# A fused graph network on one core: the node stage in groups of four chunks, and prefix rows asked for in the node stage

## The chip, the cores and the metric

The kernel is one program on one NeuronCore of a Trainium2 chip. Its time is the device time of the whole program in microseconds, launched once; it was run three times, and once more under the hardware profiler. Engine names in the profile: PE is TensorE (PEld its weight loads), DVE is VectorE, ACT is ScalarE, POOL is GpSimd, SP is SyncE, which here only starts transfers.

## The reference

Four graph layers run one after another on 3125 nodes of 64 features and 100,000 edges sorted by destination, each followed by a sum with its input and a normalisation over the features. The change touches the first layer's second half and the start of the second layer.

The first layer sends every edge through three small products (the message), then reduces the messages of each node and applies three more products:

```python
s = jax.ops.segment_sum(h, col, num_segments=n)
agg_mean = s / jnp.maximum(cnt, 1.0)
agg_max = jax.ops.segment_max(h, col, num_segments=n)
o = jnp.concatenate([x, agg_mean, agg_max, u[batch]], axis=1)
o = jnp.maximum(o @ W4 + b4, 0.0)
o = jnp.maximum(o @ W5 + b5, 0.0)
return o @ W6 + b6
```

`W4` is 160x32, `W5` 32x32, `W6` 32x64; `batch` is all zero, so `u` adds the same 32 numbers to every node. Then `x = layernorm(x + o)`. The second layer is four attention convolutions over the edges. The kernel computes them densely: a softmax over all 3125 sources of score plus the logarithm of the number of edges between the two nodes.

## The kernel before

Nodes lie in 25 chunks of 128 partitions (`NC`); seven groups hold four chunks each (`GROUPS`, the last has one). The program is a row of phases; each has its own tiles and semaphores and ends with `clear_and_free_semaphores` and a barrier of all engines (lines 103 and 104). Within a phase every engine runs its own list of instructions in the order written, and waits on semaphores that count up. `Steps.do` waits for its own instruction before the next on the same engine, `Steps.mark` doesn't.

**Message stage** (`message_phase`, prefix `ms`). 50 blocks of 4 x 512 edges. SyncE loads the stage's weights in 24 small transfers (lines 459 and 460) and then for every block the first rows, the edge attributes and the sorted destinations (466 to 469). VectorE turns destinations into a mask (582) and spreads a row over its edges (585); `stage` (551) copies the next block's source indices, for which GpSimd's 16 gathers of that block wait (523). TensorE adds the gathered rows (675) and makes the products, ScalarE the activations, VectorE running sums and maxima along the edges (596, 598), which ScalarE stores to the table `runs`. Meanwhile the edges are counted into the table `prefix`: its rows are running counts by source, so that two rows of it subtracted give a node's number of edges to every source.

**Node stage** (`node_phase`, prefix `nd`, lines 767 to 885). GpSimd gathers for each chunk the row of `runs` at each node's last edge (814), 25 gathers. Edges are cut in four quarters, so a node whose edges cross a quarter's end needs three more rows (`edge_rows`, masked by `across`). VectorE waits for all 25 gathers, then works on all chunks at once: five instructions for each of three quarters (835 to 840), and the mean and maximum into `cat` (841, 842), 128 features a node with `x`. TensorE turns `cat` chunk by chunk (857), VectorE copies it out of PSUM (844), and three products follow, each over all nodes before the next begins (865, 865, 874), with ScalarE's activations between (881, 884): features on 32 partitions, nodes along the free axis. Bias and ones enter the last product as a 33rd row. VectorE adds `x` (849) and normalises (752 to 760), with one root on ScalarE (766). The stage's eight weight loads stand on SyncE's queue in the stage itself (800 to 807).

**First convolution** (`conv_phase` with `l == 0`, prefix `c0`; the trace writes `c`). It needs for each chunk the logarithm of the edge counts: GpSimd gathers two rows of `prefix` a node (991 into `logs`, three buffers; 995 into `before`, two), VectorE subtracts (1006), ScalarE takes the logarithm in two halves (1012), VectorE makes finite what had no edge (1018), and SyncE stores it for the later convolutions (957). The prologue flips the features (1261, copies 1399 and 1532), makes keys (1297), queries (1269), values (1286), and the scores of chunks 0 and 1 (1309, 1312). VectorE's peaks (1100) add score and logarithm and take the row maximum. VectorE does subtractions 0 to 2 and four evening passes before the first peak:

```python
if l == 0:
    for c in range(3):
        sm.vector_counts(dve, c)
    for c in range(2):
        for hf in range(2):
            sm.vector_logs(dve, c, hf)
```

Then comes the loop over the chunks, whose first instruction on TensorE turns the exponentials (1025).

## Time and profile before

| | |
|---|---|
| three runs, median (lowest to highest) | 4136.4 us (4128.84 to 4138.24) |
| profiled execution, its own time | 4134.32 us |
| span of the profile, first to last instruction | 4132.5 us |
| busy: TensorE, VectorE, ScalarE, GpSimd | 68%, 72%, 31%, 47% of the span |
| mean granted TensorE clock | 0.816 of full |
| node stage | 1204 to 1310.6 us |
| first convolution's prologue | 1310.6 to 1382.6 us |

Times in the trace count from the first instruction. Busy shares are averages over stages that have different limits, so the two stages are read by themselves, from timelines and windows.

### The profile page before, as it was taken

What the parts mean: (1) busy time and instruction counts of PE and PEld (TensorE: products, weight loads), DVE (VectorE), ACT (ScalarE), POOL (GpSimd) and SP (SyncE); (2) the same over time, 40 slices, a digit from 0 to 9 for tenths busy, and PEclk for the clock granted to TensorE, in tenths of its full rate; (3) what the DMA queues carried; (4) which work ended last, traced back from release to release, by engine and by line L of the source; (5) the groups of instructions that cost most, each with busy time, mean ns of one, the idle gap of its engine ahead of it and who ended that gap; (6) DMA issues with size and microseconds to landing.
All of it is one profiled execution on the core that took longest, in us unless ns stands there. A gap on an engine that the chain in (4) does not pass through costs nothing. (4 is left out here: it accounts for less than half of the span.)

```text
span 4132.5 us, 61567 instructions
## 1 busy us (share of the span) xinstructions
PE 2815.5 (68%) x19315; PEld 2045.5 (49%) x19315; DVE 2993.9 (72%) x5272; ACT 1274.8 (31%) x2116; POOL 1959.6 (47%) x2041
## 2 busy tenths in 40 slices
PE   1365555655534777899999999716676667776397
PEld 1243333433312444566666666415566656666265
DVE  8477777787524799867677677436878777787897
ACT  0111111111111576645455455201111111111386
POOL 6677777777750144200100011077777777771300
PEclk9867777787655799999999999756778878787698
DMA  5367766676622688544344244054656565662253
GB/s 203 85 157 175 175 171 171 159 174 169 156 57 97 252 323 307 207 173 152 113 156 155 109 156 155 1 92 79 120 110 120 113 118 110 120 120 56 92 202 117
DMA packets 735930, 596.91 MB, mean 144 GB/s; under 512 B 484833, under 2 KB 675102, under 8 KB 712278
## 3 DMA queue, kind: packets, MB, share of 16 engines
q1 hardware_dynamic: 462404, 389.89, 33.4%
q0 software_dynamic: 62080, 138.85, 12.2%
q10 hardware_dynamic: 211282, 66.03, 6.6%
q8 instruction: 97, 1.59, 0.2%
q14 instruction: 67, 0.55, 0.0%
HBM read 393.96 MB, written 200.61 MB: 144 GB/s over the span
## 5 line engine op out<-in xcount | busy, mean ns | idle before, releaser
L523 POOL DMA_INDIRECT ms_got_s<-table_src,ms_st_src x782 | 798.1, 1021 | 249.0 <-issue 238.2
L1822 POOL DMA_INDIRECT sh_got_s<-sheaf_src,sh_st_src x782 | 773.5, 989 | 243.3 <-issue 237.7
L1043 PE MATMUL c_pa<-c_esT,c_v 128*64 128x128 f32 (+1 forms) x5000 | 400.9, 287 | 79.1 <-DVE c_esT L1114 61.6
L1100 DVE CUSTOM_DVE_ANT_0 c_xs<-c_pa,c_logs 128x1024 f32<-128x1024 f32 (+1 forms) x400 | 379.7, 967 | 85.1 <-PE c_pa L1312 46.0
L2004 PE MATMUL sh_pin<-ident,sh_term 128*128 128x128 f32 x3200 | 414.7, 297 | 26.3 <-DVEq L1920 26.3
L2004 PEld LDWEIGHTS sh_pin<-ident,sh_term 128*128 128x128 f32 x3200 | 412.1, 214 | 28.3 <-DVEq L1920 28.3
L1233 POOL TENSOR_SCALAR c_variance<-c_moments 128x1 f32<-128x1 f32 x100 | 76.5, 765 | 684.3 <-DVE c_moments L1467 684.1
L1043 PEld LDWEIGHTS c_pa<-c_esT,c_v 128*64 128x64 f32 (+1 forms) x5000 | 277.8, 138 | 219.1 <-issue 119.2
L1025 PE MATMUL c_pa<-ident,c_xs 128*128 128x128 f32 x2500 | 375.6, 290 | 3.7 <-DVE c_res L1421 2.9
L1309 PE MATMUL c_pa<-c_kT,c_q_st 64*128 64x512 f32 (+1 forms) x800 | 342.9, 544 | 31.4 <-DVE c_peaks L1100 30.3
L653 PE MATMUL ms_pc<-ms_hot_l,ms_hot_x 128*125 128x256 bf16 (+1 forms) x1408 | 208.1, 309 | 199.0 <-DVE ms_hot_l L557 198.5
L653 PEld LDWEIGHTS ms_pc<-ms_hot_l,ms_hot_x 128*125 128x125 bf16 x1408 | 171.4, 179 | 328.1 <-issue 327.9
L1312 PE MATMUL c_pa<-c_kT,c_q_st 64*128 64x512 f32 x600 | 324.5, 643 | 0.0
L1025 PEld LDWEIGHTS c_pa<-ident,c_xs 128*128 128x128 f32 x2500 | 281.8, 145 | 75.2 <-issue 74.4
L1070 ACT ACTIVATE c_xs<-c_xs,c_neg 128x1536 f32<-128x1536 f32 x200 | 317.8, 1589 | 0.5
L574 DVE TENSOR_TENSOR ms_sums<-ms_pc,ms_sums 125x256 f32<-125x256 f32 x704 | 297.8, 423 | 27.7 <-DVE ms_run_max L598 9.6
L1064 ACT ACTIVATE c_esT<-c_pa 128x512 f32<-128x512 f32 (+1 forms) x400 | 204.0, 514 | 316.9 <-PE c_pa L1025 316.1
L1114 DVE COPY c_esT<-c_pa 128x512 f32<-128x512 f32 x300 | 206.3, 688 | 116.5 <-PE c_pa L1025 111.8
L2020 PE MATMUL sh_pout<-ident,sh_run 128*128 128x128 f32 x400 | 85.5, 353 | 234.3 <-ACT sh_out_t L2083 234.3
L1915 DVE TENSOR_TENSOR sh_term<-sh_got_s,sh_pin 128x2048 f32<-128x2048 f32 x104 | 230.9, 2282 | 0.9
L1309 PEld LDWEIGHTS c_pa<-c_kT,c_q_st 64*128 64x128 f32 x800 | 134.6, 191 | 169.8 <-issue 139.8
L1935 DVE TENSOR_TENSOR_SCAN sh_run<-sh_cont,sh_run,sh_pin 128x512 f32<-128x512 f32 x100 | 128.0, 1280 | 105.7 <-PE sh_pin L2004 101.9
(377 smaller groups left out, 5114.9 us busy)
## 6 DMA issues: line engine op xcount, KB each, us to landing
c_logs<-logs SPq DMA_DIRECT2D x75, 1562.5 KB, 6.4
prefix<-ms_sums SPq DMA_DIRECT2D x44, 1792.0 KB
logs<-c_logs SPq DMA_DIRECT2D x25, 1562.5 KB, 9.7
at_logs<-logs SPq DMA_DIRECT2D x25, 1562.5 KB
...
sh_cont<-cont SPq DMA_DIRECT2D x100, 256.0 KB
sums<-sh_out_t ACTq DMA_DIRECT2D x100, 256.0 KB
...
```

Source lines behind the costliest of these rows:

```text
L523: pool.indirect_dma_start(got_s[u][:, i, q, :], None, dram["table_src"], bass.IndirectOffsetOnAxis(st_src[u][:, i, q:q + 1].bitcast(U32), ...
L574: dve.tensor_tensor(sums[u][:, at:at + 2, :], pc[j % 4][0:ND5 * HI, 2 * g:2 * g + 2, :], base.to_broadcast([ND5 * HI, 2, LOW]), ALU.add).t ...
L653: ins = pe.matmul(pc[j % 4][0:ND5 * HI, i:end, :], hot_x[k % 2][:, 4 * h + i, 0:ND5 * HI], hot_l[k % 2][:, 4 * h + i, :].rearrange("p (o n ...
L1025: ins = pe.transpose(self.pa[0:m, 4 + g % 3, P * j:P * j + P], self.xs[i % self.ring][:, P * k:P * k + m], ident)
L1043: ins = pe.matmul(self.pa[lo:lo + F, 7, 0:P], self.v[0:m, k, :], self.esT[0:m, k, :], start=(k < 2), stop=(k >= NC - 2), tile_position=(0, ...
L1070: act.activation(part, part, ACT.Exp, bias=self.neg[i % self.unroll][:, 0:1], accum_out=self.parts[:, ds(c * 2 + h, 1)]).then_inc(self.exp ...
L1100: dve.tensor_tensor_reduce(xs[:, lo:lo + m], scores(b, lo, m), logs[:, lo:lo + m], 1.0, -3e38, ALU.add, ALU.max, self.peaks[:, b:b + 1]).t ...
L1309: ins = pe.matmul(pa[:, 2 * (b % 2), 0:min(m, SW)], q[0:F, :], kT[0:F, lo:lo + min(m, SW)], start=True, stop=True, tile_position=(0, 0))
L1312: ins = pe.matmul(pa[:, 2 * (b % 2) + 1, 0:m - SW], q[F:P, :], kT[F:P, lo + SW:lo + m], start=True, stop=True, tile_position=(F, 0))
L1822: pool.indirect_dma_start(got_s[r][:, 4 * i + k, :], None, dram["sheaf_src"], bass.IndirectOffsetOnAxis(st_src[u][:, i, k:k + 1].bitcast(U ...
L1915: s.mark(dve.tensor_tensor(terms[k][:, :, :].rearrange("p t (a h) -> p t a h", a=4), got_s[r][:, :, 2 * H16 + H16 * b:2 * H16 + H16 * (b + ...
L2004: ins = pe.matmul(pin[j % 2][:, P * (i % 4):P * (i % 4) + P], term[:, 4 * i + 2 * k:4 * i + 2 * k + 2, :].rearrange("p t f -> p (t f)"), k ...
```

## The change

The node stage is written anew. `load_node_weights` makes 23 small loads at the head of SyncE's list in the message stage, with `W5`, `W6` and the biases four times over on four groups of 32 partitions. VectorE builds `wide5` and `wide6`, block-diagonal weights for four chunks, and combines the three masked edge rows into `rest` before it waits for any gather. Then everything goes by groups of four chunks: a wait for that group's gathers, the join, four transposes, four products by `w4` into four groups of 32 rows of a PSUM bank, one product each by `wide5` and `wide6`; the sum with `x` and the bias are two more products into the same bank; the normalisation is by groups too, with squares and roots on ScalarE. Steps of different groups are interleaved by the loops at the end of each engine's list.

The gathers of prefix rows for chunks 0 and 1, and the first of chunk 2, move to the end of GpSimd's list in the node stage. Their tiles and semaphores belong to a new phase `lg` around node stage and first convolution, which adds one phase end. In the convolution the subtractions, logarithms and evening passes of chunks 1 and 2 are spread over the prologue. The core of the diff (what only passes names along is left out):

```diff
...
         def _(sp):
+            load_node_weights(sp, io, keep["node"], weighted)
...
+def load_node_weights(sp, io, w, weighted):
+
+    sp.dma_start(w["w4"][:, :], io["L0_gnn_W4"][0:P, :]).then_inc(weighted, 16)
...
+    for k in range(4):
+        lo = M * k
+        sp.dma_start(w["w4u"][:, lo:lo + M], io["L0_gnn_W4"][P:P + M, :]).then_inc(weighted, 16)
+        sp.dma_start(w["w5"][lo:lo + M, :], io["L0_gnn_W5"]).then_inc(weighted, 16)
+        sp.dma_start(w["w6"][lo:lo + M, :], io["L0_gnn_W6"]).then_inc(weighted, 16)
+        sp.dma_start(w["b4"][lo:lo + M, :], column(io["L0_gnn_b4"])).then_inc(weighted, 16)
+        sp.dma_start(w["b5"][lo:lo + M, :], column(io["L0_gnn_b5"])).then_inc(weighted, 16)
...
+        rest, part = ph.sb("rest", [P, NC, 2 * M]), ph.sb("part", [P, NC, 2 * M])
...
+        catT = ph.sb("catT", [P, NG, SW])
+        wide5, wide6 = ph.sb("wide5", [P, 4, M]), ph.sb("wide6", [P, 4, F])
...
+        a4, a5 = ph.sb("a4", [P, NG, P]), ph.sb("a5", [P, NG, P])
...
+        got = [ph.sem(f"got{g}") for g in range(NG)]
...
+        TURN_BANK, BANK4, BANK5, BANK6 = (0, 1), (2, 3), (4, 5), (6, 7)
...
+                                        bass.IndirectOffsetOnAxis(keep["last_idx"][:, c:c + 1].bitcast(U32), 0)).then_inc(got[c // 4], 16)
+            for c in range(2):
+                early.gather_upto(pool, keep["upto"], c)
+                early.gather_before(pool, keep["upto_before"], c)
+            early.gather_upto(pool, keep["upto"], 2)
...
+            dve.memset(wide5[:, :, :], 0.0)
+            dve.memset(wide6[:, :, :], 0.0).then_inc(prepared, 1)
+            dve.wait_ge(prepared, 1)
+            for k in range(4):
+                lo = M * k
+                dve.tensor_copy(wide5[lo:lo + M, k, :], weights["w5"][lo:lo + M, :])
+                ins = dve.tensor_copy(wide6[lo:lo + M, k, :], weights["w6"][lo:lo + M, :])
+            ins.then_inc(prepared, 1)
...
             dve.wait_ge(rows_in, 48)
...
             for q in range(3):
+                to = part if q else rest
+                s.mark(dve.tensor_tensor(to[:, :, 0:M], edge_rows[:, q:q + 1, 0:M].to_broadcast([P, NC, M]),
+                                         spread(across[:, q, :], M), ALU.mult))
+                s.do(dve.tensor_tensor(to[:, :, M:2 * M], edge_rows[:, q:q + 1, M:2 * M].to_broadcast([P, NC, M]),
+                                       spread(gate[:, q, :], M), ALU.min))
+                if q:
+                    s.mark(dve.tensor_tensor(rest[:, :, 0:M], rest[:, :, 0:M], part[:, :, 0:M], ALU.add))
+                    s.do(dve.tensor_tensor(rest[:, :, M:2 * M], rest[:, :, M:2 * M], part[:, :, M:2 * M], ALU.max))
...
+            def join(g):
+                k, n = 4 * g, len(GROUPS[g])
+                dve.wait_ge(got[g], 16 * n)
+                s.mark(dve.tensor_tensor(runs[:, k:k + n, 0:M], runs[:, k:k + n, 0:M], rest[:, k:k + n, 0:M], ALU.add))
+                s.do(dve.tensor_tensor(runs[:, k:k + n, M:2 * M], runs[:, k:k + n, M:2 * M], rest[:, k:k + n, M:2 * M], ALU.max))
+                for lo, of in ((0, inv), (M, has)):
+                    ins = dve.tensor_tensor(cat[:, k:k + n, F + lo:F + lo + M], runs[:, k:k + n, lo:lo + M],
+                                            of[:, k:k + n].rearrange("p (c o) -> p c o", o=1).to_broadcast([P, n, M]), ALU.mult)
+                ins.then_inc(joined, 1)
...
+            def centre(g):
+                k, n = 4 * g, len(GROUPS[g])
+                result = pa[:, BANK6[g % 2], 0:F * n].rearrange("p (c f) -> p c f", f=F)
+                dve.wait_ge(made6, g + 1)
+                s.do(dve.tensor_reduce(mean[:, k:k + n], result, AX.X, ALU.add))
+                s.do(dve.tensor_scalar(mean[:, k:k + n], mean[:, k:k + n], 1.0 / F, None, ALU.mult))
+                dve.tensor_tensor(mid[:, k:k + n, :], result, each(mean, k, n), ALU.subtract).then_inc(taken, 1)
...
+            def variance(g):
+                k, n = 4 * g, len(GROUPS[g])
+                dve.wait_ge(squared, g + 1)
...
+            def scale(g):
+                k, n = 4 * g, len(GROUPS[g])
...
+            for g in range(NG):
+                join(g)
+                if g:
+                    centre(g - 1)
+                if g > 1:
+                    variance(g - 2)
+                if g > 2:
+                    scale(g - 3)
+            variance(NG - 2)
+            scale(NG - 3)
+            centre(NG - 1)
+            scale(NG - 2)
+            variance(NG - 1)
+            scale(NG - 1)
...
+            def result(g):
+                pe.wait_ge(act5, g + 1)
+                if g > 1:
+                    pe.wait_ge(taken, g - 1)
+                k, n = 4 * g, len(GROUPS[g])
+                to = pa[:, BANK6[g % 2], 0:F * n]
+                pe.matmul(to, a5[0:M * n, g, :], wide6[0:M * n, 0:n, :].rearrange("p k f -> p (k f)"), start=True, stop=False)
+                pe.matmul(to, keep["ident"][:, :], keep["x"][:, k:k + n, :].rearrange("p c f -> p (c f)"), start=False, stop=False)
+                ins = pe.matmul(to, ones[:, :], b6[:, 0:n, :].rearrange("p k f -> p (k f)"), start=False, stop=True)
+                ins.then_inc(made6, 1)
+
+            for g in range(NG):
+                n = len(GROUPS[g])
+                pe.wait_ge(joined, g + 1)
+                if g > 1:
+                    pe.wait_ge(copied, g - 1)
+                for j, (k, _m) in enumerate(GROUPS[g]):
+                    ins = pe.transpose(pa[:, TURN_BANK[g % 2], P * j:P * j + P], cat[:, k, :], keep["ident"][:, :])
+                ins.then_inc(turned, 1)
+                if g:
+                    result(g - 1)
+                pe.wait_ge(copied, g + 1)
+                for j in range(n):
+                    ins = pe.matmul(pa[M * j:M * j + M, BANK4[g % 2], 0:P], weights["w4"][:, :], catT[:, g, P * j:P * j + P],
+                                    start=True, stop=True, tile_position=(0, M * j))
+                ins.then_inc(made4, 1)
+                pe.wait_ge(act4, g + 1)
+                pe.matmul(pa[0:M * n, BANK5[g % 2], 0:P], wide5[0:M * n, 0:n, :].rearrange("p k m -> p (k m)"), a4[0:M * n, g, :],
+                          start=True, stop=True).then_inc(made5, 1)
+            result(NG - 1)
...
+            act.activation(cat[:, :, 0:F], keep["x"][:, :, :], ACT.Copy).then_inc(copied_x, 1)
...
+            act.wait_ge(biased, 1)
+            for g in range(NG):
+                n = len(GROUPS[g])
+                act.wait_ge(turned, g + 1)
+                act.activation(catT[:, g, 0:P * n], pa[:, TURN_BANK[g % 2], 0:P * n], ACT.Copy).then_inc(copied, 1)
+                act.wait_ge(made4, g + 1)
+                act.activation(a4[0:M * n, g, :], pa[0:M * n, BANK4[g % 2], 0:P], ACT.Relu, bias=b4u[0:M * n, 0:1]).then_inc(act4, 1)
+                act.wait_ge(made5, g + 1)
+                act.activation(a5[0:M * n, g, :], pa[0:M * n, BANK5[g % 2], 0:P], ACT.Relu, bias=weights["b5"][0:M * n, 0:1]).then_inc(act5, 1)
+                if g:
+                    squares(g - 1)
+                if g > 1:
+                    root(g - 2)
+            root(NG - 2)
+            squares(NG - 1)
+            root(NG - 1)
...
     def pool_counts(self, pool, upto, before, after):
...
+        self.early.gather_before(pool, before, 2)
+        for c in range(3, NC):
             if c >= self.buffers:
                 pool.wait_ge(self.peaked, (c - self.buffers + 1) * NS)
+            self.early.gather_upto(pool, upto, c)
+            self.early.gather_before(pool, before, c)
             after(c)
...
             if l == 0:
-                dve.memset(sm.tiny[:, :], 1e-18)
+                early.subtract(dve, 0)
             sm.vector_fold(dve, keep["ident"])
...
             if l == 0:
-                for c in range(3):
-                    sm.vector_counts(dve, c)
-                for c in range(2):
-                    for hf in range(2):
-                        sm.vector_logs(dve, c, hf)
+                early.subtract(dve, 1)
+                for hf in range(2):
+                    early.even(dve, 0, hf)
...
                 sm.vector_peak(dve, 0, 0, b, of_pair, scored)
             sm.vector_neg(dve, 0, 0)
+            if l == 0:
+                for hf in range(2):
+                    early.even(dve, 1, hf)
+                early.subtract(dve, 2)
             sm.vector_peak(dve, 1, 1, 0, of_pair, scored)
...
             if l == 0:
-                sm.vector_counts(dve, 3)
+                early.subtract(dve, 3)
                 for hf in range(2):
-                    sm.vector_logs(dve, 2, hf)
+                    early.even(dve, 2, hf)
...
                 act.activation(kT[0:F, lo:lo + m], pa[0:F, g, 0:m], ACT.Copy).then_inc(k_even, 1)
+            if l == 0:
+                early.logarithms(act, 0)
             stage(1, 1)
             stage(2, 2)
             if l == 0:
-                for c in range(3):
-                    sm.scalar_logs(act, c)
+                early.logarithms(act, 1)
             for g in range(1, NG):
                 q_rows(g)
             act.wait_ge(q_out, NG)
+            if l == 0:
+                early.logarithms(act, 2)
             for hf in range(2):
                 sm.scalar_exp(act, 0, 0, hf)
...
-            node_phase(nc, io, dram, keep)
             keep["h"] = sb("h", [P, NC, F])
-            for l in range(4):
+            with phase(nc, "lg") as first_logs:
+                keep["early"] = EdgeLogs(first_logs, dram)
+                node_phase(nc, io, dram, keep)
+                conv_phase(nc, io, dram, keep, 0)
+            for l in range(1, 4):
                 conv_phase(nc, io, dram, keep, l)
...
```

Three places as the instructions stand in the engines' lists. First GpSimd, from the node gathers to the convolution's first gathers; `upto` and `upto_before` are the two prefix indices. Before:

```order
L814 DMA nd_runs<-runs,last_idx 128x64 x25
L100 UNCONDITIONAL_BRANCH
L103 ISA
L1220 UNCONDITIONAL_BRANCH
L1222 MEMSET c0_esT 1x3200
L1224 MEMSET c0_power 128x1
L991 DMA c0_logs0<-prefix,upto 128x3200
L995 DMA c0_before0<-prefix,upto_before 128x3200
L991 DMA c0_logs1<-prefix,upto 128x3200
L995 DMA c0_before1<-prefix,upto_before 128x3200
L991 DMA c0_logs2<-prefix,upto 128x3200
```

and of the change:

```order
L836 DMA nd_runs<-runs,last_idx 128x64 x25
L1027 DMA lg_logs0<-prefix,upto 128x3200
L1033 DMA lg_before0<-prefix,upto_before 128x3200
L1027 DMA lg_logs1<-prefix,upto 128x3200
L1033 DMA lg_before1<-prefix,upto_before 128x3200
L1027 DMA lg_logs2<-prefix,upto 128x3200
L100 UNCONDITIONAL_BRANCH
L103 ISA
L1352 UNCONDITIONAL_BRANCH
L1354 MEMSET c0_esT 1x3200
L1356 MEMSET c0_power 128x1
L1033 DMA lg_before0<-prefix,upto_before 128x3200
```

Five gathers now stand ahead of the phase's end (line 103) and the memsets; the sixth stays behind them.

Second, TensorE in the node stage. Before:

```order
L857 MATMUL nd_pt<-ident,nd_cat 128x128 x25
L860 MATMUL nd_pu<-nd_u0,nd_w4u 32x1
L865 MATMUL nd_pt<-nd_catT,nd_w4 32x512 x6
L865 MATMUL nd_pt<-nd_catT,nd_w4 32x128
L865 MATMUL nd_pt<-nd_a4,nd_w5 32x512 x6
L865 MATMUL nd_pt<-nd_a4,nd_w5 32x128
L874 MATMUL nd_pt<-nd_w6,nd_a5 128x64 x25
```

and of the change, the first two groups:

```order
L930 MATMUL nd_pa<-node_u0,node_w4u 128x1
L952 MATMUL nd_pa<-ident,nd_cat 128x128 x4
L958 MATMUL nd_pa<-nd_catT,node_w4 32x128 x4
L962 MATMUL nd_pa<-nd_a4,nd_wide5 128x128
L952 MATMUL nd_pa<-ident,nd_cat 128x128 x4
L941 MATMUL nd_pa<-nd_wide6,nd_a5 128x256
L942 MATMUL nd_pa<-x,ident 128x256
L943 MATMUL nd_pa<-nd_b6,nd_ones 128x256
L958 MATMUL nd_pa<-nd_catT,node_w4 32x128 x4
L962 MATMUL nd_pa<-nd_a4,nd_wide5 128x128
```

The result of a group (lines 941 to 943) stands behind the transposes of the next one (952).

Third, VectorE at the start of the first convolution. Before:

```order
L1130 TENSOR_TENSOR c0_fold<-ident 128x64
L1399 COPY c0_esT<-c0_pa 64x512 x3
L1403 COPY c0_kT<-c0_pa 64x512 x3
L1006 TENSOR_TENSOR c0_logs0<-c0_logs0,c0_before0 128x3125
L1006 TENSOR_TENSOR c0_logs1<-c0_logs1,c0_before1 128x3125
L1006 TENSOR_TENSOR c0_logs2<-c0_logs2,c0_before0 128x3125
L1018 SCALAR_TENSOR_TENSOR c0_logs0<-c0_logs0 128x1536
L1018 SCALAR_TENSOR_TENSOR c0_logs0<-c0_logs0 128x1589
L1018 SCALAR_TENSOR_TENSOR c0_logs1<-c0_logs1 128x1536
L1018 SCALAR_TENSOR_TENSOR c0_logs1<-c0_logs1 128x1589
L1096 ISA
L1100 ISA c0_xs0,c0_peaks<-c0_pa,c0_logs0 128x1024
```

and of the change:

```order
L1040 TENSOR_TENSOR lg_logs0<-lg_logs0,lg_before0 128x3125
L1260 TENSOR_TENSOR c0_fold<-ident 128x64
L1531 COPY c0_esT<-c0_pa 64x512 x3
L1535 COPY c0_kT<-c0_pa 64x512 x3
L1040 TENSOR_TENSOR lg_logs1<-lg_logs1,lg_before1 128x3125
L1053 SCALAR_TENSOR_TENSOR lg_logs0<-lg_logs0 128x1536
L1053 SCALAR_TENSOR_TENSOR lg_logs0<-lg_logs0 128x1589
L1226 ISA
L1230 ISA c0_xs0,c0_peaks<-c0_pa,lg_logs0 128x1024
```

One subtraction and two evening passes (1536 and 1589 columns) have left the place between the key copies and the first peak (line 1100, now 1230), and one subtraction stands ahead of the copies; they follow behind chunk 0's peaks.

## Rows read from the trace of the kernel before

**Rows 1.** Windows (us, each engine's busy time, TensorE clock, DMA): node stage and prologue.

```profile
1204.00:1310.60 106.60, 33.70 (x105) 19.10 (x105) 38.58 (x40) 7.34 (x4) 23.59 (x25) 0.55 0.05 11
1310.60:1382.60 72.00, 40.14 (x131) 23.04 (x132) 34.73 (x51) 23.31 (x30) 12.24 (x12) 0.57 0.61 240
```

**Rows 2.** Timeline of GpSimd, node stage: start us, duration, idle before; last gather.

```profile
1234.59 0.94 POOL L814 DMA_INDIRECT nd_runs<-runs,last_idx  x1 [0.30 <-issue]
```

**Rows 3.** Timeline of VectorE, node stage.

```profile
1237.58 0.18 DVE L835 TENSOR_SCALAR nd_off<-nd_across 128x25 f32<-128x25 f32 x1 [26.00 <-DMA nd_runs<-runs,last_idx]
...
1239.65 0.99 DVE L838 TENSOR_TENSOR nd_part<-nd_part,nd_off 128x800 f32<-128x800 f32 x1
...
1298.48 1.82 DVE L849 TENSOR_TENSOR nd_res<-nd_pt,x 128x1600 f32<-128x1600 f32 x1 [35.37 <-PE nd_pt L874]
```

**Rows 4.** Timeline of VectorE, prologue of the first convolution.

```profile
1311.45 0.06 DVE L1393 MEMSET c_tiny<- 128x1 f32 x1 [0.83 <-PEq L104]
...
1320.30 0.69 DVE L1403 COPY c_kT<-c_pa 64x512 f32<-64x512 f32 x1 [0.16 <-PE c_pa L1297]
1327.05 3.42 DVE L1006 TENSOR_TENSOR c_logs<-c_logs,c_before 128x3125 f32<-128x3125 f32 x1 [6.06 <-DMA c_before<-prefix,upto_before]
...
1346.26 6.87 DVE L1018 SCALAR_TENSOR_TENSOR c_logs<-c_logs 128x1536 f32<-128x1536 f32 x4
1353.16 1.22 DVE L1100 CUSTOM_DVE_ANT_0 c_xs<-c_pa,c_logs 128x1024 f32<-128x1024 f32 x1
```

**Rows 5.** Timeline of GpSimd, prologue: first prefix gather.

```profile
1314.57 0.95 POOL L991 DMA_INDIRECT c_logs<-prefix,upto  x1 [0.27 <-POOL c_power L1224]
```

**Rows 6.** Timeline of TensorE, prologue and loop of the first convolution.

```profile
1322.29 1.98 PE L1269 MATMUL c_pa<-c_esT,conv_wq 65*128 65x512 f32 x4
...
1356.55 2.07 PE L1269 MATMUL c_pa<-c_esT,conv_wq 65*128 65x512 f32 x2
...
1382.61 2.79 PE L1025 MATMUL c_pa<-ident,c_xs 128*128 128x128 f32 x12 [0.77 <-DVE c_res L1423]
...
1391.44 0.66 PE L1043 MATMUL c_pa<-c_esT,c_v 128*64 128x128 f32 x8
1392.03 0.66 PE L1025 MATMUL c_pa<-ident,c_xs 128*128 128x128 f32 x4
```

**Rows 7.** Timeline of ScalarE, prologue and loop.

```profile
1321.43 1.28 ACT L1012 ACT_TABLE_LOAD   x1
1330.50 3.08 ACT L1012 ACTIVATE c_logs<-c_logs,c_tiny 128x1536 f32<-128x1536 f32 x2 [7.79 <-DVE c_logs L1006]
...
1383.73 0.60 ACT L1064 ACTIVATE c_esT<-c_pa 128x512 f32<-128x512 f32 x1 [13.11 <-PE c_pa L1025]
```

**Rows 8.** Windows: most of the message stage, and the prologue's last 30 us.

```profile
200.00:1100.00 900.00, 527.14 (x2448) 351.01 (x2448) 697.57 (x1262) 158.80 (x253) 692.71 (x674) 0.75 0.69 170
1353.00:1383.00 30.00, 27.69 (x80) 16.53 (x81) 13.79 (x36) 6.51 (x9) 3.75 (x4) 0.50 0.55 213
```

**Rows 9.** Timeline of SyncE, message stage: first weight load, first edge rows.

```profile
132.76 0.34 SPq L459 DMA_DIRECT2D ms_w<-in_L_gnn_W  x1
...
144.08 2.09 SPq L466 DMA_DIRECT2D ms_first_rows<-spread  x4
```

**Rows 10.** Timeline of VectorE, start of the message stage.

```profile
150.95 0.69 DVE L582 TENSOR_TENSOR ms_cont<-ms_seq 128x512 f32<-128x512 int32 x1 [11.43 <-DMA ms_seq<-in_dst_seq]
...
153.25 0.18 DVE L551 COPY ms_st_src<-src 128x16 int32 x1 [0.29 <-DVE ms_of_dst L585]
```

**Rows 11.** Timeline of GpSimd, message stage: first and seventeenth gather.

```profile
140.31 1.00 POOL L523 DMA_INDIRECT ms_got_s<-table_src,ms_st_src  x1 [7.80 <-DVE ms_st_src L551]
...
160.81 0.94 POOL L523 DMA_INDIRECT ms_got_s<-table_src,ms_st_src  x1 [0.30 <-issue]
```

**Rows 12.** Waits (us in total, times, longest) in the message stage.

```profile
POOL ms_got_s L523 <- issue: 238.2, 771, 1.2
```

**Rows 13.** Timeline of TensorE, late in the message stage.

```profile
1107.97 0.79 PE L675 MATMUL ms_p<-ident,ms_got_s 128*128 128x128 f32 x2 [8.61 <-DMA ms_got_s<-table_src,ms_st_src]
```

221 lines of the change are left out of this document (105 added, 116 removed).

## The prediction

> **What bounds the kernel now.** The times come first: the profiled execution took 4134.3 us round a span of 4132.5, and the change lies in 180 us of it. The table of windows [rows 1] shows that stretch: the node stage (1204 to 1310.6 us) lasts 106.6 us with VectorE busy for 38.6 and TensorE for 33.7, and the prologue of the first convolution (1310.6 to 1382.6) 72.0 us with VectorE busy for 34.7 and TensorE for 40.1. No engine is near full: both are chains, in which one engine works while the others wait.
>
> The timelines give the links. GpSimd's gathers of node rows are 1.25 us apart (0.94 and 0.30 of issue [rows 2]), so 25 take 31.2 us. VectorE waits 26.0 us for the last to land, and only at 1237.58 begins its 17 instructions over all 25 chunks [rows 3]. They end at 1255.1; four rounds of TensorE and an evacuation follow, ending with VectorE's wait of 35.4 us at 1298.48; the sum and the normalisation take 12.1 us more. So 33.4 + 17.5 + 43.4 + 12.1 = 106.4 us in series.
>
> The prologue then waits for data that no instruction of the node stage makes. The first prefix rows are asked for at 1314.57 [rows 5], and VectorE's first subtraction stands until 1327.05 for them; three subtractions and four evening passes end at 1353.1, where the first peak starts [rows 4]. Before that VectorE had been free from 1321.0 (last key copy, 1320.30 plus 0.69). From the first peak to the first transpose of the loop at 1382.61 [rows 6] the time goes by TensorE, busy for 27.7 of 30 us at a granted clock of 0.50 [rows 8].
>
> **The change, part by part.** A VectorE instruction over n elements of a partition costs about 0.16 us + 1.04 ns n: 0.99 for 800 and 1.82 for 1600 [rows 3]. That gives 0.29 for 128, 0.43 for 256.
>
> *Work ahead of the gathers.* Memsets, wide weights and masks are some 25 small instructions, 4.3 us by the same line. The masked edge rows, now in a tile of their own, are 10 instructions of 800, 9.7 us. Both run while the gathers land: they end near 1218.7, when the first three groups of four chunks are nearly all there (1.25 us a gather and some 3 to land). The later groups land 5 us apart, sooner than the pipeline asks.
>
> *The pipeline over seven groups.* I take each engine's order as it stands. The round that repeats is: VectorE centres group g-1 (0.43 + 0.16 + 0.43, 1.1 with the waits), takes the variance of g-2 (0.6), scales g-3 (0.6), joins g+1 (four of 128, 1.0); TensorE turns group g+1 and only then makes the result of g, which VectorE awaits. VectorE's part is 3.3 us. TensorE's depends on the clock. At 0.50, a transpose takes 0.23 (12 in 2.79) and a product of 512 columns 2.0 (one, two instructions, in 2.07 at 1356.55); at full clock 0.15 and 1.0 (two in 1.98 at 1322.29) [rows 6]. Four transposes and three products of 256 columns are then 3.9 us, or 2.1. With 0.2 for passing between engines the round is 7.4 us at half clock, 5.6 at full. TensorE's other work for a group (four products of 128 columns, one for the fifth layer) and ScalarE's copy (0.60 for 512 columns [rows 7]) and two short activations fit beside VectorE's 3.3. The one table load inside (1.28 [rows 7]) falls where ScalarE waits anyway; without that cover it costs 1.3.
>
> Before, the clock stood at 0.55 of full over the node stage [rows 1], and over the message stage, whose TensorE work comes in short bursts of the same kind, at 0.75 [rows 8]. The new stage is like the latter; I take the middle, 6.45 a round. First centring: 1218.7 + 1.0 (join) + 7.0 (turn, copy, three products, two activations, and the second turn ahead of the result) = 1226.7. Five rounds of 6.45, less 1.7 for two rounds without a variance or scale and a last group of one chunk: 1257.3. The tail, three short steps for each of the last two groups: 5.7. End at 1263.0 for 1310.6: **-47.6 us**.
>
> *The prologue.* The prefix gathers go out at about 1235.8 to 1241.8, behind the node gathers on GpSimd's queue. Before, the first pair was there 12.5 us after the first request [rows 4, 5], and five took under 25, so all land before 1261: subtraction 0 does not wait. It delays VectorE's three copies by 3.4 us, but the third of these needs TensorE's last transposes, so the key copies end as before, 10.4 us after the start. Then subtraction 1 (3.42) and the two evening passes of chunk 0 (half of the 6.87 for four [rows 4], 3.44) lead to the first peak at +17.3, where it was +42.5: **-25.3 us**. ScalarE's logarithms of chunk 0 (1.28 + 3.08 [rows 7], from +10.4) end at +14.8, in time. The work moved behind the first peaks (two evening passes and subtraction 2, 6.9 us) lies beside TensorE's cold 29.4 us, of which VectorE has some 12 busy; it costs nothing as long as that stretch belongs to TensorE. The exponential of chunk 0 now waits for the logarithms of chunk 2, which end some 18 us after the first peak; the loop needs it at 29.4.
>
> *The weights.* The stage's 23 loads move to the head of SyncE's queue in the message stage, ahead of 24 weight loads and the first edge blocks. One costs 0.47 us ((144.08 - 132.76) / 24 [rows 9]); 23 are 10.9, less 0.6 for not waiting for the memsets: all that SyncE loads there comes 10.3 us later. VectorE waits for it (11.43 at 150.95), and queued behind that wait is the copy at 153.25 [rows 10] for which GpSimd's seventeenth gather waits. That gather starts at 160.81 [rows 11]; the copy would end at 163.7, some 0.7 before the gather can start. GpSimd has no idle time in the stage but its own issue gaps, 238.2 us in 771 [rows 12], so it cannot catch up; and at 1107.97 TensorE waits 8.61 for a gather [rows 13], so the end moves with it. **+3.6**, bounds 0 and 10.3. After that block the chain behind the gathers has slack again.
>
> *One more phase end* after the first convolution: **+0.8**, as the gap at 1311.45 [rows 4]. A sync, no transfer.
>
> Sum: -47.6 - 25.3 + 3.6 + 0.8 = -68.5, so 4134.3 becomes 4065.8. The median of the three runs is 4136.4, 2.1 above the profiled one, which would make 4067.9. I forecast **4067**. (A measurement here tells about 0.2%, 8 us, from no change.)
>
> **Two rules against the trace.** TensorE spent 27.7 of 30 us at work and stayed at 0.50, 1.2 GHz [rows 8]. The Trainium skill (TensorE: Matmul & The Clock Gate, "What's actually happening") says that the throttled state is the default and that activity releases it; by it a stage that keeps TensorE at work would run at 2.4 GHz, the second case below. The trace disagrees for this stretch.
>
> The new stage changes between full-array transposes and products on four column groups, 14 times. In the loop such changes stand in the trace without a gap: products on 64-column tiles at 1391.44, transposes at 1392.03, 0.59 apart for eight instructions [rows 6]. The Trainium skill (TensorEngine Tiling (Array Packing), "Key Properties") says that a change of tiling mode drains the engine. If a drain cost one cold transpose, 0.2 us, the sum would be 2.8 worse, 4070.
>
> **The rivals.**
> 1. *Full clock.* Rounds of 5.6 and a first pass of 5.2 end the stage at 1256.2 (-54.4), and the prologue's last stretch falls to what VectorE needs, about 22 for 29.4 (-7.4). With -25.3 and +4.4: 4051.6. For it: the clock reached 1.00 in the short product runs of the prologue (two in 1.98). Against: rows 8.
> 2. *Half clock and a late message stage.* Rounds of 7.4 end at 1269.4 (-41.2), SyncE's 10.3 go through whole: -41.2 - 25.3 + 10.3 + 0.8 = -55.4, 4078.9.
> 3. *The prologue's gain is given back.* The convolution's loop, 375 us, runs on the same gathers and stores; if the third and fourth chunk's rows come late by what was won, -25.3 is lost: 4091. Against: the request for chunk 3 waits for chunk 0's peaks, which move as well.
> 4. *Slower.* The late start takes the message stage from GpSimd to the chain VectorE-TensorE-ScalarE: each of 50 blocks then lasts as long as the chain, not 16 gathers of 1.25. Per block it decides from 72 / 50 = 1.4 us up; at 2 us it gives +100 - 72, 4162. Against: TensorE waits for gathers even late in the stage [rows 13].
> 5. *No change*: the groups run one after another after all, seven passes of 8.5 (cold) + 3 us, which end the stage near 1305 (-5), and the prologue's gain is given back as in 3; with +4.4 that is 4134.
>
> **How the numbers follow.** Forecast 0.52 (4058 to 4074), full clock 0.20, half clock and late 0.20, given back 0.04, no change 0.02, slower 0.02. The range takes the first three with the bounds of the load delay and the drain: 4046 to 4086. Faster 0.96, within 0.2% 0.02, slower 0.02.
>
> **What would show it.** Right: VectorE's masked rows done before 1222 and the first join right behind; results of consecutive groups 6 to 7 us apart; the stage 55 to 60 us long; no wait for prefix rows before the first peak, which starts 17 us into the convolution; the loop 46 us in; GpSimd's seventeenth message gather 3 to 4 us later and the message stage longer by as much. Wrong: rounds above 8 us, gathers for which a join waits, a first peak that waits for ScalarE, or a message stage longer by over 10 us.

## The result, and the profile after

| | kernel before | changed kernel |
|---|---|---|
| median, us | 4128.8 (4123.6 to 4138.2, 7 runs) | 4109.9 (4104.1 to 4114.3, 7 runs) |
| ratio | 1 | 0.9948 (95%: 0.9936 to 0.9959) |
| span of the profiled execution, us | 4132.5 | 4104.6 |

The change makes the kernel faster by 0.5%: 21 us by the ratio, 19 by the medians. I had forecast 67 to 69 and a range from 4046 to 4086. The two profiled executions differ by 27.9 us. The table of windows of the changed kernel shows the masks of the node stage, the rest of that stage, the prologue of the first convolution, and its loop:

```profile
core 0: us, PE busy (x) PEld busy (x) DVE busy (x) ACT busy (x) POOL busy (x), PEclk, DMA share, GB/s
1207.00:1222.00 15.00, 0.55 (x2) 0.49 (x2) 14.31 (x38) 1.54 (x1) 11.86 (x9) 0.50 0.16 35
1222.00:1270.60 48.60, 35.48 (x131) 20.71 (x132) 19.28 (x75) 13.22 (x36) 20.12 (x23) 0.50 0.47 180
1270.60:1316.60 46.00, 39.89 (x132) 22.84 (x132) 34.21 (x49) 23.14 (x30) 7.95 (x7) 0.61 0.55 200
1316.60:1735.00 418.40, 321.84 (x2247) 209.77 (x2247) 333.28 (x573) 258.29 (x331) 129.06 (x90) 0.81 0.67 251
```

Each row has the stretch and its length, then the busy time of every engine with its instructions in brackets, the granted clock of TensorE, the DMA share and GB/s. The same view of the loop in the kernel before:

```profile
1382.60:1758.60 376.00, 291.86 (x2247) 189.73 (x2247) 332.14 (x573) 257.69 (x331) 128.07 (x90) 0.91 0.73 280
```

Read the counts first: 2247, 573, 331 and 90 instructions in both, VectorE busy for 332 and 333 us. The loop does the same work and lasts 42 us longer. The clock is lower, 0.81 for 0.91, and the transfers are *less* dense (0.67 for 0.73), so they are not what holds it. Up to the loop the gain is all there: its first transpose, at 1382.61 before [rows 6], starts at 1316.59, 66.0 us sooner. The chunk's own mark is VectorE's maximum over its peaks; the first and the last of 25, in the view of that line, before:

```profile
L1106 DVE TENSOR_REDUCE c_neg<-c_peaks x25: 156/157/158, 1359.6 to 1738.8; 128x1 f32<-128x4 f32 x25
```

and after:

```profile
L1236 DVE TENSOR_REDUCE c_neg<-c_peaks x25: 156/157/158, 1293.6 to 1714.8; 128x1 f32<-128x4 f32 x25
```

That is 379.2 / 24 = 15.80 us a chunk before, 421.2 / 24 = 17.55 after. So 66.0 - 42.0 = 24.0, and the remaining 3.9 of the 27.9 lie behind the loop, in stages that the change does not touch. From the last mark to the end of the span it is 2393.7 us before and 2389.8 after, and 2390 to 2397 in those runs below that add no products to the loop.

**The cause stands in three rows.** ScalarE's timeline in one chunk of the loop, before (start, duration, engine, line; in brackets the idle time ahead and what ended it):

```profile
1507.08 0.60 ACT L1064 ACTIVATE c_esT<-c_pa 128x512 f32<-128x512 f32 x1 [0.20 <-PE c_pa L1025]
1507.70 1.28 ACT L1012 ACT_TABLE_LOAD   x1
1512.85 3.09 ACT L1012 ACTIVATE c_logs<-c_logs,c_tiny 128x1536 f32<-128x1536 f32 x2 [3.87 <-DVE c_logs L1006]
```

and after:

```profile
1473.09 0.60 ACT L1194 ACTIVATE c_esT<-c_pa 128x512 f32<-128x512 f32 x1 [0.69 <-PE c_pa L1155]
1477.06 1.28 ACT L1047 ACT_TABLE_LOAD   x1 [3.38 <-DVE lg_logs L1040]
1478.36 3.09 ACT L1047 ACTIVATE lg_logs<-lg_logs,lg_tiny 128x1536 f32<-128x1536 f32 x2
```

Before, the load of the logarithm's table follows the copy at once and the wait for VectorE's subtraction stands behind it, at the activation: the load costs nothing. After, ScalarE waits first and loads then: 1.28 us lie between the subtraction's end and the logarithms, in 22 of the 25 chunks. Behind the logarithms comes ScalarE's next copy for TensorE, and then the products that wait for it; their longest wait grows by 1.4 us. TensorE's waits for that copy over the loop, before and after (us in total, times, longest):

```profile
PE c_pa L1043 <- ACT c_esT L1064: 17.3, 20, 1.3
PE c_pa L1173 <- ACT c_esT L1194: 40.6, 21, 2.7
```

Behind these products VectorE waits. Its waits over the loop, before:

```profile
DVE c_esT L1114 <- PE c_pa L1025: 16.2, 31, 1.4
DVE c_xs L1100 <- PE c_pa L1309: 12.9, 19, 2.2
```

and after:

```profile
DVE c_esT L1244 <- PE c_pa L1155: 38.7, 44, 1.8
DVE c_xs L1230 <- PE c_pa L1441: 21.0, 17, 2.1
DVE c_xs L1230 <- PE c_pa L1444: 10.7, 5, 2.1
```

The sum goes from 29.1 to 70.4, 41 of the 42 us. All of it is put down to TensorE, which is only where the late load arrives; ScalarE's own rows show its source.

In the code it is one line. The logarithms moved into a class, and their method got a second wait, for the memset of the tiny constant, which now happens in the stage before:

```diff
-    def scalar_logs(self, act, c):
+    def logarithms(self, act, c):
+        act.wait_ge(self.guarded, 1)
         act.wait_ge(self.counted, c + 1)
```

ScalarE's records show it: in the changed kernel a semaphore instruction of 0.017 us, at the line of the wait for `counted`, stands directly ahead of 22 of the 23 loads, which start 0.05 us behind its start; in the kernel before there is none, and the activation carries the wait.

### The profile page after: what moved, and what is told of

Its sections match the earlier page's. It is cut to its first block and busy times, and to the rows that moved or that the text cites. A ratio compares the mean times of both kernels' runs of the same rounds, so it can differ in the third digit from the quotient of the medians.

```text
span 4104.6 us, 61798 instructions
## 1 busy us (share of the span) xinstructions
PE 2822.2 (69%) x19343; PEld 2047.5 (50%) x19343; DVE 2990.2 (73%) x5343; ACT 1282.2 (31%) x2149; POOL 1963.0 (48%) x2041
## 5 line engine op out<-in xcount | busy, mean ns | idle before, releaser
L1173 PE MATMUL c_pa<-c_esT,c_v 128*64 128x128 f32 (+1 forms) x5000 | 413.2, 293 | 92.0 <-DVE c_esT L1244 51.4
L1173 PEld LDWEIGHTS c_pa<-c_esT,c_v 128*64 128x64 f32 (+1 forms) x5000 | 286.1, 142 | 234.7 <-issue 121.5
L1155 PE MATMUL c_pa<-ident,c_xs 128*128 128x128 f32 x2500 | 385.8, 295 | 3.7 <-DVE c_res L1551 2.9
L1230 DVE CUSTOM_DVE_ANT_0 c_xs<-c_pa,c_logs 128x1024 f32<-128x1024 f32 (+1 forms) x300 | 284.9, 968 | 61.1 <-PE c_pa L1444 36.4
L1200 ACT ACTIVATE c_xs<-c_xs,c_neg 128x1536 f32<-128x1536 f32 x200 | 317.7, 1589 | 0.4
```

The costliest lines, as they stand in the source:

```text
L1155: ins = pe.transpose(self.pa[0:m, 4 + g % 3, P * j:P * j + P], self.xs[i % self.ring][:, P * k:P * k + m], ident)
L1173: ins = pe.matmul(self.pa[lo:lo + F, 7, 0:P], self.v[0:m, k, :], self.esT[0:m, k, :], start=(k < 2), stop=(k >= NC - 2), tile_position=(0, ...
L1200: act.activation(part, part, ACT.Exp, bias=self.neg[i % self.unroll][:, 0:1], accum_out=self.parts[:, ds(c * 2 + h, 1)]).then_inc(self.exp ...
L1230: dve.tensor_tensor_reduce(xs[:, lo:lo + m], scores(b, lo, m), logs[:, lo:lo + m], 1.0, -3e38, ALU.add, ALU.max, self.peaks[:, b:b + 1]).t ...
```

## The experiments

The theory (A in the expectations): the table load that now stands behind the wait makes the chain of every chunk longer, and the clock falls oftener in the longer pauses. The rivals: the gathers and stores hold the loop's end (B, rival 3 of the prediction), or the clock alone falls oftener (C).

Times of the runs below are medians beside runs of the kernel before on the same chip (4133.9 to 4138.6 in these). Ratios are to that kernel, with their 95% interval.

### Is it the wait?

**n1**, the change with the second wait for chunk 0 alone:

```diff
+        if c == 0:
             act.wait_ge(self.guarded, 1)
         act.wait_ge(self.counted, c + 1)
```

> Changed kernel, with the second wait of the logarithms (for the semaphore of the memset) made for chunk 0 alone. Theory A (the table load now stands behind a wait of its own for VectorE's subtraction, 1.28 us more in the chain of nearly every chunk of convolution 0's loop, and the clock falls oftener in the longer chunks): the load is back ahead of the wait, the distance of first peaks in the loop falls from 17.55 us a chunk to the 15.8 of the kernel before, and the time by (17.55 - 15.8) x 24 = 42 us, from 4110 to about 4068. Rival B (the loop's end is held by the gathers and stores of prefix rows, so that the prologue's gain is given back there): the loop keeps its end, 4110. Rival C (the clock alone falls oftener because of the loop's place in time, the load is hidden): 4100 to 4110, the load moves but the distance stays over 17.

4072.3 us, ratio 0.9849 (0.9833 to 0.9866). The load is back ahead of the wait, and a chunk takes (1678.0 - 1294.6) / 24 = 15.98 us:

```profile
1474.28 1.28 ACT L1048 ACT_TABLE_LOAD   x1
1479.51 3.09 ACT L1048 ACTIVATE lg_logs<-lg_logs,lg_tiny 128x1536 f32<-128x1536 f32 x2 [3.95 <-DVE lg_logs L1040]
...
L1237 DVE TENSOR_REDUCE c_neg<-c_peaks x25: 156/157/158, 1294.6 to 1678.0; 128x1 f32<-128x4 f32 x25
```

Theory A expected about 4068; B and C are out, since neither gives the loop 38 us back for one wait.

**n2**, the other way round: the kernel before with such a wait.

```diff
+        act.wait_ge(self.tiny_set, 1)
         act.wait_ge(self.counted, c + 1)
```

> Kernel before, with one wait added to the logarithms: for a new semaphore that the memset of the tiny constant raises, which is long up. Theory A: that alone brings the distance of chunks from 15.8 to about 17.5, 4129 becomes 4160 to 4171. Rivals B and C: a wait for something long done costs under 0.1 us a chunk, 4129 to 4132.

4176.5 us, ratio 1.0109 (1.0092 to 1.0126): 40.8 us slower than the kernel before, 17.39 us a chunk. The expected 4160 to 4171 was counted from 4129; from the 4135.7 measured beside it, the growth of 31 to 42 us holds. One wait for something long done costs 1% of the kernel.

```profile
1541.56 1.28 ACT L1014 ACT_TABLE_LOAD   x1 [3.30 <-DVE c_logs L1007]
...
L1108 DVE TENSOR_REDUCE c_neg<-c_peaks x25: 156/157/157, 1358.1 to 1775.5; 128x1 f32<-128x4 f32 x25
```

**p4**, the change with its two waits in the other order:

```diff
-        act.wait_ge(self.guarded, 1)
         act.wait_ge(self.counted, c + 1)
+        act.wait_ge(self.guarded, 1)
```

> The changed kernel with its two waits ahead of the logarithms in the other order: first for the subtraction, then for the memset. In the changed kernel the wait written last stands by itself ahead of the table load, and the one written first is the activation's own. If that is the mechanism, the wait that stands by itself is now the one for the memset, long done; the load runs ahead of the subtraction's end and the time is n1's, 4072. If the number of waits matters and not their order: 4110.

4068.4 us, ratio 0.9833 (0.9814 to 0.9851), as n1. So it is not the number of waits: the one written last stands by itself ahead of the load, and what counts is which one that is. ScalarE's records have the semaphore instruction here too, ahead of the same 22 loads, but it asks for the memset's semaphore and ends at once; the activation carries the wait for `counted`:

```profile
1477.51 1.28 ACT L1047 ACT_TABLE_LOAD   x1
1482.74 3.09 ACT L1047 ACTIVATE lg_logs<-lg_logs,lg_tiny 128x1536 f32<-128x1536 f32 x2 [3.94 <-DVE lg_logs L1040]
```

### How much is the load, how much the clock?

The load is 1.28 us and a chunk lost 1.75. **p1** is the changed kernel with two products that nothing reads:

```diff
                 apply(4)
+                if l == 0:
+                    for n in range(2):
+                        pe.matmul(pa[:, 5, 0:SW], keep["ident"][:, :], keep["x"][:, 0:8, :].rearrange("p c f -> p (c f)"),
+                                  start=True, stop=True)
```

> The changed kernel as it is (two waits ahead of every logarithm), with the two unread products in TensorE's pause. It parts the 42 us of the loop in two. If the clock stays at 1.00, a chunk costs what the chain with the table load costs at full clock, 16.4 to 16.5 us by the shortest chunks of the changed kernel: 24 x (17.55 - 16.45) = 26 us less than 4110, 4084. Then 24 x (16.45 - 15.1) = 32 us of the loss is the load itself and the rest the clock. If the clock falls all the same, 4100 to 4120.

4111.6 us, ratio 0.9942 (0.9924 to 0.9959): nothing gained, and neither 4084 nor a clock of 1.00. The two products shorten TensorE's wait for VectorE's copy, but the wait for ScalarE's copy behind the late logarithms stays, up to 2.7 us in a chunk, and the clock still falls (0.89 over the loop):

```profile
PE c_pa L1173 <- ACT c_esT L1194: 43.6, 17, 2.7
```

**q1** fills that pause too, with transposes of group 4 that the real ones overwrite:

```diff
+                if l == 0:
+                    for n in range(4):
+                        for j, (k, m) in enumerate(GROUPS[4]):
+                            pe.transpose(pa[0:m, 5, P * j:P * j + P], sm.xs[i % 3][:, P * k:P * k + m], keep["ident"][:, :])
                 turn(4)
                 apply(2)
```

> p1 with the second pause filled too: the four transposes of group 4 are made four times more ahead of the real ones, 16 transposes of 0.13 us in the pause of 2.66 us in which TensorE waits for the copy behind the late logarithms. If the clock then stays at 1.00, a chunk of the changed kernel takes 16.45 us, 4084 in all, and of the 42 us about 24 x (16.45 - 15.1) = 32 are the table load and the rest is the clock. If the clock still falls, chunks of 17.8 to 18.9 stay and the split is read from the rows of the changed kernel alone, 4105 to 4115.

4090.6 us, ratio 0.9892 (0.9875 to 0.9908). The clock is 1.00 throughout, and a chunk takes (1690.1 - 1292.9) / 24 = 16.55:

```profile
1341.00:1712.00 371.00, 332.13 (x2564) 217.99 (x2565) 307.89 (x535) 241.66 (x313) 125.87 (x84) 1.00 0.70 265
...
L1236 DVE TENSOR_REDUCE c_neg<-c_peaks x25: 156/157/158, 1292.9 to 1690.1; 128x1 f32<-128x4 f32 x25
```

It misses the expected 4084 by 7. The filling also stands in the last chunks, where it costs time: the last distance of VectorE's marks in the loop is 14.28 us and the next one 48.42, for 10.62 and 39.40 in the changed kernel.

**n8** is the counterpart with the load in its cover: n6 (below) with p1's two products.

> n6 with two products of 512 columns that nothing reads in TensorE's pause of 2.9 us in each chunk of convolution 0's loop. The clock falls to 0.50 there in about half of the chunks, which then last 15.6 to 17.5 us instead of 15.1. If TensorE's idle time there is why, the clock stays at 1.00, all chunks take 15.1 to 15.2, and the time falls by up to (15.56 - 15.1) x 24 = 11 us against n6, to 4056 (21 us where chunks average 15.98 as in n1). If the filling meets the clock at 0.50, it lasts 4 us instead of 2 and delays the products behind it: 5 to 20 us slower.

4053.5 us, ratio 0.9792 (0.9767 to 0.9818), 13 us less than n6 and 12 less than n7 (below), which differs from n6 only in one gather and ran beside n8. (The expectation called it filling a pause of 2.9 us; the products stand some groups ahead of it, and shorten it.)

```profile
1341.00:1656.00 315.00, 268.70 (x1996) 161.93 (x1996) 294.33 (x503) 228.83 (x291) 118.38 (x80) 1.00 0.80 307
...
L1239 DVE TENSOR_REDUCE c_neg<-c_peaks x25: 156/157/158, 1290.6 to 1656.4; 128x1 f32<-128x4 f32 x25
```

That is 15.24 us a chunk with VectorE busy for 294 of 315: the loop is VectorE's. At full clock the late load costs 16.55 - 15.24 = 1.31 us a chunk, 31 us, close to its own duration. Both means hold the cost of the filling in the last chunks; most chunks take 16.44 to 16.48 us in q1 and 15.09 to 15.13 in n8, 1.35 apart, and but for the first and last few, the shortest of the changed kernel and of the kernel before, with no filling, are the same: 16.46 and 15.10. The other 11 of the 42 (17.55 - 15.80 = 1.75) are the clock: a kernel whose TensorE pauses longer runs more of its products at 1.2 GHz (0.81 for 0.91 of full over the loop).

### Were the predicted gains there?

**n3** is n1 with the first convolution in its old order: gathers, subtractions, evening passes and logarithms as before the change.

> n1 with the order of the kernel before in the first convolution: all prefix gathers on GpSimd there, three subtractions and four evening passes ahead of the first peak, three logarithms together. It leaves the node stage, the weight loads and the phase end of the change. Theory A with the prologue's gain kept: 25 us above n1, about 4093, first peak 42 us after the convolution's start. Rival B (prologue's gain given back in the loop): the same time as n1, within 5 us.

4098.4 us, ratio 0.9914 (0.9898 to 0.9931). Against n1 the prologue's part is 4098.4 - 4072.3 = 26.0 us (predicted 25.3), and none is given back in the loop (16.02 and 15.98 us a chunk). VectorE waits for the prefix rows three times again:

```profile
1280.98 3.42 DVE L1036 TENSOR_TENSOR lg_logs<-lg_logs,lg_before 128x3125 f32<-128x3125 f32 x1 [6.70 <-DMA lg_before<-prefix,upto_before]
1289.14 3.42 DVE L1036 TENSOR_TENSOR lg_logs<-lg_logs,lg_before 128x3125 f32<-128x3125 f32 x1 [4.74 <-DMA lg_before<-prefix,upto_before]
1296.79 3.42 DVE L1036 TENSOR_TENSOR lg_logs<-lg_logs,lg_before 128x3125 f32<-128x3125 f32 x1 [4.23 <-DMA lg_before<-prefix,upto_before]
```

The node stage with its loads and the phase end is n3 against the kernel before, 4135.7 - 4098.4 = 37.3 us; by the rows of the changed kernel it is 43.8 less 3.1 (below), 40.7. Between them stands the message stage, whose end scatters: the first node gather starts at 1204.1 in the kept execution of n3 and at 1208.4 in that of n1, with the same message stage.

**n5** is n1 with the node weights loaded behind the message stage's blocks:

```diff
-            load_node_weights(sp, io, keep["node"], weighted)
             sp.wait_ge(wz, 1)
...
             sp.wait_ge(weights, 16 * 24)
+            load_node_weights(sp, io, keep["node"], weighted)
```

> n1 with the 23 loads of the node weights behind the message stage's blocks on SyncE instead of ahead of its first loads. By the term of the prediction GpSimd's seventeenth gather starts 20.5 us behind the first instead of 23.8, and the message stage ends 3.3 to 3.6 us sooner: 4069. Rival: the stage makes it good later, or the loads at its end are waited for: no difference, 4072.

4066.2 us, ratio 0.9828 (0.9801 to 0.9855). That is 6 under n1, but the intervals overlap, so the 3.6 are not resolved by times. The starts of the first node gather are clearer: 1204.1 to 1210.4 us, 1207.6 on average, in the ten kept executions with the loads ahead (the changed kernel's among them), and 1199.2 to 1204.6, 1202.6 on average, in the five that have none there. So the loads ahead cost about 5 us, and the scatter of single executions is as large. The place is: GpSimd's seventeenth message gather in the changed kernel

```profile
164.47 1.47 POOL L526 DMA_INDIRECT ms_got_s<-table_src,ms_st_src  x1 [4.13 <-issue]
```

and in n5

```profile
160.47 1.39 POOL L526 DMA_INDIRECT ms_got_s<-table_src,ms_st_src  x1 [0.30 <-issue]
```

### What bounds the new node stage?

TensorE in one round of the changed kernel, 7.15 us from transposes (L952) to transposes:

```profile
1239.04 1.11 PE L952 MATMUL nd_pa<-ident,nd_cat 128*128 128x128 f32 x4 [0.93 <-DVE nd_cat L885]
1239.95 1.06 PE L941 MATMUL nd_pa<-nd_wide,nd_a 128*128 128x256 f32 x2
...
1242.94 0.66 PE L958 MATMUL nd_pa<-nd_catT,node_w 128*32 128x128 f32 x8
1244.09 0.80 PE L962 MATMUL nd_pa<-nd_a,nd_wide 128*128 128x128 f32 x2 [0.49 <-ACT nd_a L986]
1246.20 1.11 PE L952 MATMUL nd_pa<-ident,nd_cat 128*128 128x128 f32 x4 [1.32 <-DVE nd_cat L885]
```

**n6** moves VectorE's join ahead of the centring of the group two back:

```diff
+            join(0)
             for g in range(NG):
-                join(g)
+                if g + 1 < NG:
+                    join(g + 1)
                 if g:
                     centre(g - 1)
```

> n1 with VectorE's join of a group moved one group ahead, before the centring of the group two back. If the round of 7.15 us in the node stage is the ring join - transposes - result - centring - scaling - join, TensorE has its transposes' input early and the round falls to its own work and the two activations between, 5.9 us: the stage ends 5 x 1.25 = 6 to 8 us sooner than in n1, about 4061. If TensorE at half clock is the bound already, no change within 2 us; if the joins then wait for gathers (5.0 us a group), 2 to 4 us.

4067.0 us, ratio 0.9841 (0.9824 to 0.9857), 5 us under n1 and 6 over the 4061 that was expected; the intervals overlap. From the first node gather to the first subtraction it takes 59.5 us where n1 takes 63.0, so 3.5 us are shown. One round fell further than expected, to 3.55 us: TensorE had worked without a pause over 0.5 us since 1225.8, and from 1229.0 the clock was 1.00. At 1239.2 it is 0.50 again, though no pause of TensorE in these 10 us is over 0.55, and the next two rounds take 5.4 and 5.6 us; why it falls, no run shows. VectorE's joins wait for gathers, 1.8 to 2.5 us each from 1232 on, but TensorE's transposes hardly wait for them. Two rounds' transposes:

```profile
1230.91 0.60 PE L954 MATMUL nd_pa<-ident,nd_cat 128*128 128x128 f32 x4
...
1234.46 0.60 PE L954 MATMUL nd_pa<-ident,nd_cat 128*128 128x128 f32 x4
```

and the windows of the stage from there to the convolution:

```profile
1229.00:1239.20 10.20, 8.02 (x56) 4.67 (x56) 4.88 (x17) 5.27 (x12) 7.76 (x9) 1.00 0.13 26
1239.30:1260.00 20.70, 16.34 (x56) 9.25 (x54) 11.91 (x48) 5.93 (x20) 7.33 (x8) 0.50 0.79 313
1260.00:1267.40 7.40, 0.00 (x0) 0.02 (x1) 0.02 (x1) 0.00 (x0) 0.03 (x1) 0.50 0.59 251
```

The last row is a find: every engine idle for 7.4 us, while the DMA works. VectorE is done at 1260.0; the fifth prefix gather, issued at 1247.8, lands 17.4 us later, and some 2 us after that the next phase begins. Without such a wait the same phase end leaves VectorE idle for 0.99 us (changed kernel, 1270.69). The early gathers are a new floor under the node stage, hidden in the changed kernel, whose stage ends at 1269.7 anyway. **n7** leaves one of the five to the convolution:

```diff
-            early.gather_upto(pool, keep["upto"], 2)
...
+        self.early.gather_upto(pool, upto, 2)
         self.early.gather_before(pool, before, 2)
```

> n6 with the first rows of chunk 2 asked for in the convolution instead of the node stage. In n6 VectorE's last step of the node stage ends at 1260.0, but the convolution begins at 1267.4, when the fifth prefix gather (issued at 1247.8) has landed at 1265.3. If the phase's end waits for that landing, four gathers land some 3.5 us sooner and the convolution starts 3.5 us sooner: 4063. If it waits for something else: 4067, the same start.

4065.5 us, ratio 0.9822 (0.9797 to 0.9848). From the first node gather to the first subtraction it takes 56.1 us where n6 takes 59.5: 3.4 less, where 3.5 were expected. So the phase's end does wait for the landing. The times, 4063 expected, can't tell the two apart.

**n4** tries the clock by itself: n1 with products ahead of the rounds.

```diff
+            for n in range(8):
+                pe.matmul(pa[:, BANK5[1], 0:SW], keep["ident"][:, :], keep["x"][:, 0:8, :].rearrange("p c f -> p (c f)"),
+                          start=True, stop=True)
             pe.wait_ge(prepared, 2)
```

> n1 with eight products of 512 columns that nothing reads, at the head of TensorE's list in the node stage, beside VectorE's masks. It asks whether the stage's half clock comes from TensorE's idle time ahead of it. If so, the granted clock is 1.00 at the first transposes, and the rounds fall from 7.15 us to about 5.6 as long as it lasts; if the clock goes by the rounds themselves (TensorE busy 5 of 7.15 us), it falls back to 0.50 within the stage, and most rounds stay at 7.15. The stage can't end before the first prefix rows have landed, 1266 us, so the time moves by 4 us at most, 4068 to 4073.

One execution, 4068.1. The clock is 1.00 from 1209.3 to 1216.2 and 0.50 again before the first transposes: the eight products end at 1213.9, and TensorE then idles for 5.3 us. The rounds are 6.2 to 7.2 us, as in the changed kernel. This says nothing of warm rounds; n6 did.

### Together

**p2** joins one wait, the join ahead, the later third rows, the late weights and the loop's filling, meant to end three chunks early. **p3** adds, ahead of `first(2)`,

```diff
+            pe.wait_ge(k_even, 4)
+            if l == 0:
+                for n in range(5):
+                    pe.matmul(pa[:, 6, 0:SW], keep["ident"][:, :], keep["x"][:, 0:8, :].rearrange("p c f -> p (c f)"),
+                              start=True, stop=True)
             first(2)
```

> What helped, together: one wait, the join one group ahead, the third prefix rows later, the loop's filling (not in the last three chunks, where n8 lost 2 to 6 us), and the node weights loaded behind the message stage's blocks. From n8 (4053.5): 2 us for the rows, 3.5 for the weights, 4 for the loop's end: 4044, bounds 4038 to 4050.

> p2 with five more unread products of 512 columns between the key products and the first peak, where TensorE waits 5.3 us for VectorE. In n6 the clock falls there to 0.50 and stays until the loop. If that pause is why, the stretch from the first peak to the loop (29.4 us) falls to what VectorE needs, about 22: 4037. If the clock falls anyway, the products last 2 us each and delay the score products behind them by about 5 us: 4049.

p2 takes 4040.1 us, ratio 0.9772 (0.9755 to 0.9788); p3 takes 4036.3, ratio 0.9763 (0.9747 to 0.978), the fastest here, by 74 us under the change as it was. The two intervals overlap; the windows show what the five products did. The prologue up to the first peak and from there to the loop, in p2:

```profile
1258.50:1275.00 16.50, 12.58 (x53) 6.67 (x53) 14.31 (x11) 11.99 (x17) 4.89 (x4) 0.81 0.57 208
1275.00:1304.40 29.40, 27.29 (x78) 16.10 (x78) 19.82 (x38) 11.16 (x14) 4.17 (x4) 0.50 0.68 249
```

and in p3:

```profile
1255.00:1271.50 16.50, 16.47 (x63) 8.62 (x63) 14.31 (x11) 11.93 (x17) 4.94 (x4) 0.87 0.57 208
1271.50:1295.40 23.90, 19.92 (x79) 12.77 (x78) 19.48 (x38) 11.21 (x14) 4.45 (x4) 0.74 0.74 277
```

With the pause ahead of the first peak filled, 29.4 us become 23.9.

## Why the prediction was wrong

- **Node stage, -47.6 predicted.** From the first node gather to VectorE's first instruction of the convolution: 106.8 us before, 63.0 after, -43.8. The masks ended at 1221.3 (the 1218.7 of the sum, the message stage's 3.1 on top, hold within 0.5); from the first centring the five rounds took 6.1 to 7.2 us, 33.5 in all for the sum's 30.6, the clock being 0.50 throughout. This is the cold case, whose 7.4 were near; I had taken the middle. The ring of join, transposes, result and centring that the sum assumed is what the rows show. (The terms of rival 1, a first pass of 5.2 and rounds of 5.6, add up to an end at 1256.9, not 1256.2.)
- **Prologue, -25.3.** First peak 16.5 us into the convolution (17.3 predicted), loop 45.9 after (46.7). 71.2 before less 45.9 is 25.3. VectorE from the second subtraction to the first peak, to be read against [rows 4]:

```profile
1279.96 3.42 DVE L1040 TENSOR_TENSOR lg_logs<-lg_logs,lg_before 128x3125 f32<-128x3125 f32 x1
1283.29 3.48 DVE L1053 SCALAR_TENSOR_TENSOR lg_logs<-lg_logs 128x1536 f32<-128x1536 f32 x2
1287.14 1.23 DVE L1230 CUSTOM_DVE_ANT_0 c_xs<-c_pa,lg_logs 128x1024 f32<-128x1024 f32 x1 [0.37 <-DVE lg_logs L1053]
```

- **Weights, +3.6.** The seventeenth gather starts 3.7 us later (3.4 by its distance from the first), the node stage 3.1; over all kept executions it is about 5 (n5 above). **Phase end, +0.8.** From the last chunk's mark to the first of the next convolution it is 39.6 us before and 39.4 after: it cost nothing.
- **The loop, not in the sum: +42.0.** This is the step that failed: the term for the loop was nothing, and it was 42.0 us. The prediction went from the loop's start to the kernel's end as if the loop could only be moved, and rival 3, the one that spoke of the loop, had the right stretch and the wrong mechanism: it asked for late rows, while the transfers are less dense than before. 66.0 - 42.0 leaves 24.0. What was moved into a class was not the same instructions: a wait was added to a method that runs 25 times, and I priced neither it nor what it does to the load behind it. To name what is queued behind every added wait would have found it; the load was in [rows 7], ahead of the wait that the activation carries, and costed only for chunk 0. The rest of the sum is near: up to the loop it had -69.3 us, and the trace has -66.0.
- **The rule on the clock.** From its first peak to the loop the prologue ran at 0.50 with TensorE busy for 27.3 of 29.5 us, as in [rows 8]; the node stage ran at 0.50 too, with longer pauses. The Trainium skill (TensorE: Matmul & The Clock Gate, "What's actually happening") says that the default is throttled and activity releases it. I weighed it only as an all-or-nothing case. n8 and q1 agree with it over 300 us of loop, n6 for 10 us of the node stage, and p3 where a pause ahead of the stretch was filled. Against it stand the stretch of [rows 8], cold for all its work in both kernels, and n6's fall to 0.50 at 1239.2 behind pauses of 0.55 us at most. Why the one stays cold once it has begun so, and the other falls, no run here shows.
